# Three elementwise jobs of a linear-attention layer move from GpSimd to VectorE

### What is the reference?

```python
h = _layernorm(x) * (1 + ca) + sa              # the rows' scale and shift
x = x + ga * _L1_attn_ref(h, ...)

def _L1_attn_ref(x, ...):
    h = rmsnorm(x, norm1_w)
    x = x + _gla(h, ...)                       # linear attention in chunks of 64 tokens
    h2 = rmsnorm(x, ffn_norm_w)
    ffn = silu(h2 @ w_gate) * (h2 @ w_up) @ w_down
    return x + ffn
# end of _gla:
    o = rmsnorm(o, gnorm_w) * gate * sigmoid(gate)
    return o.reshape(Bb, Tt, VAL_DIM) @ wo
```

### Which lines change?

GpSimd's four functions and its loop over the steps are removed; VectorE does the same operations between its own, in this order. The waits on semaphores stay with the operations. The rows of a coming batch are scaled and shifted right after they are normed; each unit's low half stands ahead of the next unit's multiplication; the gate is scaled behind the second mask.

```diff
 (GpSimd)
-            def scale_gate(ln, i):
-                pool.wait_ge(ln.silu_done.sem, ln.silu_done.done(i))
...
-                nc.gpsimd.tensor_tensor(g, g, by, ALU.mult).then_inc(ln.gs_done.sem, 1)
-            def scale_rows(ln, i):
...
-            def shift_rows(ln, i):
...
-            def act_low(ln, i, c):
-                pool.wait_ge(ln.fh_done.sem, ln.fh_done.after(i, c + 1))
-                src = ln.t1[:].rearrange("p t d -> p (t d)")[:, (c % 2) * 512:(c % 2 + 1) * 512]
-                nc.gpsimd.tensor_tensor(ln.act[1][:, c % 2, :], src, ln.act[0][:, c % 2, :].bitcast(F32), ALU.subtract).then_inc(ln.fl_done.sem, 1)
-            for now, back, coming, later in steps():
-                if back:
-                    act_low(*back, 0)
-                if coming:
-                    scale_rows(*coming)
-                if back:
-                    act_low(*back, 1)
-                if coming:
-                    shift_rows(*coming)
-                if back:
-                    act_low(*back, 2)
-                if now:
-                    scale_gate(*now)
-                if back:
-                    for c in range(3, ki):
-                        act_low(*back, c)
 (VectorE)
+            def modulated(ln, i):
+                dve.wait_ge(ln.normed.sem, ln.normed.done(i))
+                nc.vector.tensor_tensor(ln.pre[:], ln.pre[:], ln.rows[:, 1:2, :].to_broadcast([P, TILES, D]), ALU.mult).then_inc(ln.scaled.sem, 1)
+                dve.wait_ge(ln.scaled.sem, ln.scaled.done(i))
+                nc.vector.tensor_tensor(ln.pre[:], ln.pre[:], ln.rows[:, 0:1, :].to_broadcast([P, TILES, D]), ALU.add).then_inc(ln.h0_done.sem, 1)
+            def act_low(ln, i, c):
+                dve.wait_ge(ln.fh_done.sem, ln.fh_done.after(i, c + 1))
+                src = ln.t1[:].rearrange("p t d -> p (t d)")[:, (c % 2) * 512:(c % 2 + 1) * 512]
+                low(nc, ln.act[1][:, c % 2, :], src, ln.act[0][:, c % 2, :]).then_inc(ln.fl_done.sem, 1)
+            def scale_gate(ln, i):
+                dve.wait_ge(ln.silu_done.sem, ln.silu_done.done(i))
...
+                nc.vector.tensor_tensor(g, g, by, ALU.mult).then_inc(ln.gs_done.sem, 1)
...
             normed_rows(lanes[1])
+            modulated(lanes[1], 0)
             for now, back, coming, later in steps():
...
                 if coming and back:
                     layer_root(coming[0])
                     normed_rows(coming[0])
+                    modulated(*coming)
                 if back:
+                    act_low(*back, 0)
                     hidden(*back, 1)
                 if now:
                     own_blocks(*now, 1)
                 if back:
+                    act_low(*back, 1)
                     hidden(*back, 2)
                 if now:
                     masked(*now, 1)
+                    scale_gate(*now)
                 if back:
+                    act_low(*back, 2)
                     hidden(*back, 3)
                 if now:
                     states(*now, 1, chunks - 1)
                 if back:
+                    act_low(*back, 3)
                     hidden(*back, 4)
                 if coming:
                     first_root(*coming)
...
                 if back and coming:
+                    act_low(*back, 4)
                     hidden(*back, 5)
+                    act_low(*back, 5)
                 if coming:
                     low_half(*coming, 1)
```

More of the change, by code:

```diff
@@ L1669, in _ @@
             pool.wait_ge(small_loaded, 48)
-            def scale_gate(ln, i):
-                pool.wait_ge(ln.silu_done.sem, ln.silu_done.done(i))
-                g = ln.gs.rearrange("p t n -> p (t n)").rearrange("p (a v) -> p a v", v=hv)
-                by = gnorm[:].rearrange("p (o v) -> p o v", o=1).to_broadcast([P, TILES * heads, hv])
-                nc.gpsimd.tensor_tensor(g, g, by, ALU.mult).then_inc(ln.gs_done.sem, 1)
-            def scale_rows(ln, i):
-                pool.wait_ge(ln.normed.sem, ln.normed.done(i))
-                nc.gpsimd.tensor_tensor(ln.pre[:], ln.pre[:], ln.rows[:, 1:2, :].to_broadcast([P, TILES, D]), ALU.mult).then_inc(ln.scaled.sem, 1)
-            def shift_rows(ln, i):
-                pool.wait_ge(ln.scaled.sem, ln.scaled.done(i))
-                nc.gpsimd.tensor_tensor(ln.pre[:], ln.pre[:], ln.rows[:, 0:1, :].to_broadcast([P, TILES, D]), ALU.add).then_inc(ln.h0_done.sem, 1)
-            def act_low(ln, i, c):
-                pool.wait_ge(ln.fh_done.sem, ln.fh_done.after(i, c + 1))
-                src = ln.t1[:].rearrange("p t d -> p (t d)")[:, (c % 2) * 512:(c % 2 + 1) * 512]
-                nc.gpsimd.tensor_tensor(ln.act[1][:, c % 2, :], src, ln.act[0][:, c % 2, :].bitcast(F32), ALU.subtract).then_inc(ln.fl_done.sem, 1)
-            for now, back, coming, later in steps():
-                if back:
-                    act_low(*back, 0)
-                if coming:
-                    scale_rows(*coming)
-                if back:
-                    act_low(*back, 1)
-                if coming:
-                    shift_rows(*coming)
-                if back:
-                    act_low(*back, 2)
-                if now:
-                    scale_gate(*now)
-                if back:
-                    for c in range(3, ki):
-                        act_low(*back, c)
         @block.tensor
@@ L2075, in normed_rows @@
                 norm_rows(nc, ln.pre, ln.pre, ln.mv, ln_root.root[:, ln.q]).then_inc(ln.normed.sem, 1)
+            def modulated(ln, i):
[9 more added lines that the diff above has]
+                dve.wait_ge(ln.silu_done.sem, ln.silu_done.done(i))
+                g = ln.gs.rearrange("p t n -> p (t n)").rearrange("p (a v) -> p a v", v=hv)
+                by = gnorm[:].rearrange("p (o v) -> p o v", o=1).to_broadcast([P, TILES * heads, hv])
+                nc.vector.tensor_tensor(g, g, by, ALU.mult).then_inc(ln.gs_done.sem, 1)
             def root_norm(ln, out, src, root, done):
```

### What does the profiler show before the change?

How to read it: one execution, slowest core, us unless ns; L and a number is a source line. 1 busy time by engine, 2 the same in 40 slices (tenths; PEclk the granted TensorE clock), 3 DMA queues, 4 the chain that set the end, 5 groups by cost and what they waited for, 6 DMA issues and landing times. The chain is left out here.

```text
span 2622.2 us, 45176 instructions
## 1 busy us (share of the span) xinstructions
PE 2437.6 (93%) x15736; PEld 2126.6 (81%) x15736; DVE 1918.4 (73%) x4702; ACT 1283.9 (49%) x2866; POOL 340.5 (13%) x332
## 2 busy tenths in 40 slices
PE   4999999999999999999998999977999999669997
PEld 2899999999999999999997788865677777558886
DVE  4777777777777777777776787766777775369997
ACT  1555555555555555555554333325545554145552
POOL 4700000000000000000210233321223321110000
PEclk7999999999999999999998999987999999879999
DMA  4411112112121121111311101211000000021111
GB/s 142 143 56 66 57 48 83 48 49 75 55 77 48 49 75 48 66 57 56 107 56 35 35 27 52 67 48 55 31 31 31 31 31 19 27 90 35 53 37 45
DMA packets 82826, 146.97 MB, mean 56 GB/s; under 512 B 6368, under 2 KB 59888, under 8 KB 82304
## 3 DMA queue, kind: packets, MB, share of 16 engines
q1 hardware_dynamic: 79168, 133.62, 14.3%
q0 software_dynamic: 3520, 11.54, 1.4%
HBM read 61.15 MB, written 16.88 MB: 30 GB/s over the span
## 5 line engine op out<-in xcount | busy, mean ns | idle before, releaser
L647 ACT ACTIVATE att_probs<-att_probs,att_neg_top 128x128 f32<-128x128 f32 (+3 forms) x512 | 283.4, 555 | 266.7 <-DVE att_neg_top L736 263.9
L736 DVE CUSTOM_DVE_ANT_0 att_probs<-att_work,keep_causal 128x128 f32<-128x128 f32 (+3 forms) x512 | 227.5, 488 | 73.4 <-PE att_work L66 63.0
L71 DVE TENSOR_TENSOR att_probs_tl<-att_work,att_probs_th 128x384 fp32r<-128x384 f32 (+1 forms) x384 | 206.2, 593 | 4.4 <-ACT att_probs_th L659 4.4
L64 PE MATMUL att_proj<-moef_first_hTh,att_staged 128*128 128x512 f32 x512 | 200.7, 392 | 6.3 <-DVE moef_first_hTl L71 3.9
L66 PE MATMUL att_proj<-moef_first_hTh,att_staged 128*128 128x512 f32 x512 | 202.2, 395 | 0.0
L65 PE MATMUL att_proj<-moef_first_hTl,att_staged 128*128 128x512 f32 x512 | 201.9, 394 | 0.0
L627 ACT ACTIVATE att_qkTh<-att_proj 128x512 fp32r<-128x512 f32 x256 | 148.9, 588 | 86.6 <-PE att_proj L66 86.5
L659 ACT ACTIVATE att_probs_th<-att_work 128x384 fp32r<-128x384 f32 (+1 forms) x384 | 174.1, 532 | 23.6 <-PE att_work L531 23.5
L71 DVE TENSOR_TENSOR att_qkTl<-att_proj,att_qkTh 128x512 fp32r<-128x512 f32 x256 | 165.1, 684 | 18.3 <-ACT att_qkTh L627 18.3
L744 DVE TENSOR_SCALAR att_probs<-att_probs,att_inv_total 128x128 f32<-128x128 f32 (+3 forms) x512 | 170.7, 397 | 4.6
L531 PE MATMUL att_work<-keep_ident,att_probs 128*128 128x128 f32 x1280 | 164.3, 275 | 10.3 <-DVE att_probs L744 10.3
(11 more groups left out here) (437 smaller groups left out, 7229.9 us busy)
## 6 DMA issues: line engine op xcount, KB each, us to landing
att_staged<-moef_arena SPq DMA_DIRECT2D x128, 512.0 KB, 2.9
att_x_in<-in_x_dram SPq DMA_DIRECT2D x8, 512.0 KB, 5.6
att_raw<-in_wqk_dram POOLq DMA_DIRECT2D x16, 256.0 KB, 3.2
att_x_res<-in_x_dram SPq DMA_DIRECT2D x8, 512.0 KB, 4.9
x<-att_raw SPq DMA_DIRECT2D x8, 512.0 KB, 3.2
moe_residual<-x SPq DMA_DIRECT2D x8, 512.0 KB, 4.7
x<-moe_y SPq DMA_DIRECT2D x8, 512.0 KB, 3.3
x<-gla_t SPq DMA_DIRECT2D x8, 512.0 KB, 2.9
```

The source lines that it names most:

```text
L64: nc.tensor.matmul(out, still[0], moving[0], start=start, stop=False, **kw)
L71: return nc.vector.tensor_tensor(out, whole, high.bitcast(F32), ALU.subtract)
L647: nc.scalar.activation(row, row, ACT.Exp, bias=neg_top[:, i:i + 1], scale=-1.0, accum_out=total[:, i:i + 1]).then_inc(exp_done.sem, 1)
L736: nc.vector.tensor_tensor_reduce(out=probs[:, off[i]:off[i + 1]], in0=work[:, bank, col:col + n], in1=keep["causal"][:, S - n:S], scale=-s ...
```

### What were the times without the change?

| | |
|---|---|
| time, median of 3 | 2620.47 us (2620.05 to 2625.42) |
| profiled execution | 2623.8 us, span 2622.2 us |
| TensorE (PE) busy | 2437.6 us, 93% |
| VectorE (DVE) busy | 1918.4 us, 73% |
| ScalarE (ACT) busy | 1283.9 us, 49% |
| GpSimd (POOL) busy | 340.5 us, 13% |
| step from 1888 to 1948 us | PE 55.45, DVE 44.79, ACT 30.70, POOL 14.85 us |

### Faster or slower?

Run time went up by 0.87%.

The kernel is slower: 2642.14 us in the median (2641.6 to 2648.97) against 2620.4 us, a ratio of 1.0087 with a 95% interval of 1.0068 to 1.0106. The profiled execution of the changed kernel took 2648.97 us, 6.8 us above its median; its span is 25.1 us longer than the profiled one of before.

A forecast was written before the change was run, and what follows sets the result against it. It took TensorE, running almost without a gap in a loop of products, silu and VectorE's multiplication, as the bound. Six steps at about 2 us make 12 us, the first step may add 1: 2632 us, range 2623 to 2641.

The forecast's parts named there:

- The direction and the place: Slower (0.74), from scale and shift ahead of the first unit's low half and the second unit's multiplication in linear-attention steps.
- the forecast loss per step, about 2 us: Linear-attention steps with both batches: about 2 us lost in each of six, 12 us together.
- the next products 2.3 us late: TensorE's products after the down products start near 1970.9 us, some 2.3 us late, behind scale, shift and low half.
- 1969.4: Start of the down products, before at 1967.10: rows normed at 1966.3, then 2.4 us scale and shift, 0.6 us low half.
- which leaves about 2 us of it: Later in the step two more stalls vanish while two low halves move before multiplications; about 2 us of delay remains.
- the low halves to cost little: Most of VectorE's subtractions, about 0.69 us per unit, fall where it waits for silu, so they cost little.
- The first step, forecast to add 1 us: Beyond the six steps with both batches, the first step may add 1 us.
- GpSimd's subtraction did block VectorE: A four-column VectorE operation took 1.15 us instead of 0.16 beside it; without it the root ends about 1 us earlier.
- The way to the other side: GpSimd stalls cost VectorE more than shown; with shorter low halves each step gains 1 us, 2613 us; faster 0.09.

### Why was the prediction wrong?

The change put three jobs of GpSimd on VectorE, and the forecast was 2632 us (2623 to 2641); measured were 2642.14 us against 2620.4. The direction and the place were right; the forecast loss per step, about 2 us, was too small.

The main cause: in each of the six steps that have all three batches, VectorE scales and shifts the coming rows, 1.22 and 1.23 us, and makes the first unit's low half, 0.68 us, between two multiplications of the feed-forward part. TensorE's next products in its program order need that low half, so it idles 2.33 us, and in five of the six steps of the profiled execution its clock then fell to 1.2 GHz. With the scale and shift moved to the wait before the next multiplication, and all the same work on VectorE, the kernel took 2623.59 us against 2623.24 us of the kernel before on the same chip.

**The gap.** The prediction followed VectorE's line and had the next products 2.3 us late (its terms add up to 1969.3 us for the down products, where it wrote 1969.4); the trace has TensorE idle for 2.33 us. That the loss comes from where the two operations stand, and not from VectorE's load, is shown by the run that only moved them: VectorE's busy time stayed at 48.9 us per step, and the gap and the loss went away. With the shift alone moved the gap was 1.03 to 1.08 us, and the kernel took 2628.54 us.

**The step that failed: "which leaves about 2 us of it".** The prediction let the delay shrink from 2.3 to 2 us over the rest of the step, as two more blocks of VectorE by GpSimd vanish there, and took the low halves to cost little. The delay grew to about 2.9 us, for the low half of the fourth unit stands behind six recurrences of the states (3.08 us) on VectorE, and TensorE waited another 0.57 us for it. The only step of the changed kernel that kept full clock took 62.67 us against 59.80 us of one before, 2.9 us more.

**The term that was left out: TensorE's clock.** The prediction priced the products behind the gap at their usual speed. For some 3 us soon after the gap the granted clock was 0.50, and matmuls that take 0.39 us took 0.63 us; over 10 us with the gap in them it was 0.83 in five steps and 1.00 in one. Steps with that fall alone took 64.07 to 64.22 us, 1.4 to 1.6 us more than the step without it; one with a second fall, at its start, took 65.03 us. Smaller gaps came with the shift alone moved (1.03 to 1.08 us) and with the scale and shift as the only work moved to VectorE (1.69 to 1.73 us): behind none of these twelve did the clock fall, and the step grew by about the gap. The Trainium skill, "TensorE: Matmul & The Clock Gate", section "HAM oscillation — how this bites in real kernels", describes a kernel whose TensorE waits in every round of its loop, longer than here, and starts again at the lower clock each time. The trace agrees in five of six steps, with the 0.83 above, and not in the remaining one.

**The sum.** In the profiled execution the six steps came to 26.3 us more than before (20.9 us in the first five, 5.4 us in the sixth). Six times 2.9 us of waiting is 17.4 us, which leaves 8.9 us to the clock. By estimate some 7.5 us of that are the five falls behind a gap, at 1.4 to 1.6 us each; the rest fits the falls at a step's start, two here and one before. The first step, forecast to add 1 us, took 65.2 us instead of 66.9 us; the stage also began 1.2 us later, and what follows the six steps took 0.6 us less. That is 25.1 us together, the difference of the spans. The median of the changed kernel is 6.8 us under its profiled execution, and only this one has a trace. Its mean granted clock was 0.964, that of the three other executions 0.968 to 0.969, so the clock probably cost less in them. Six times 2.9 us on top of 2620.4 us would be 2637.8 us, inside the forecast range; how the last 4.3 us to the median come about stays open.

**What was right.** GpSimd's subtraction did block VectorE: a four-column operation of 0.16 us took 1.15 us and ended at 1965.08, with GpSimd's operation ending at 1965.06, and in the six steps after the change no four-column operation of the roots took over 0.17 us. The six recurrences went from 3.99 to 3.08 us. The Trainium skill, "SBUF — State Buffer", section "Who interferes with whom", says that a VectorE instruction with two SBUF inputs contends with a GpSimd instruction that reads SBUF, and that the later one waits until the other is done; the trace agrees, with the 1.15 us above. The way to the other side, a faster kernel through fewer such blocks, did not come true. Even with the gap taken out, by moving the scale and shift, the kernel was only as fast as before (ratio 1.0002, interval 0.9992 to 1.0012): its repeating steps took 60.1 to 60.8 us against 59.6 to 60.3 us, although VectorE had got some 3 us per step back. What made up for them was mostly the stage's first step, 63.7 us against 66.9 us; how much of that is TensorE's clock, which was low in this step in every run, is not shown.

### What carries over to other kernels?

When work moves to another engine, look at each place where it is put for what that engine's next instruction releases; the same 2.45 us per step brought no gap in front of a multiplication that had to wait for silu, and most of the 21.7 us by which the kernel got slower in front of one that TensorE was waiting for. An idle gap of TensorE is to be priced with what comes behind it: here about 1 us cost about 1 us, but 2.3 us cost up to 1.6 us more through the clock, in five cases of six. Putting each low half right ahead of the next multiplication also leaves it behind whatever long work stands there, and TensorE's down products wait for that as well, here 0.57 us per step.

### What was not expected of the hardware?

- A gap of 2.33 us on TensorE was followed by a granted clock of 0.50 in five cases, and by an unchanged one in the remaining case; the gap was the same to 0.01 us (2.32 to 2.33 us). After gaps of 1.03 to 1.08 us (six steps) and of 1.69 to 1.73 us (six steps) it never fell.
- At the start of a step TensorE has two shorter waits close together, 0.9 to 1.2 us and 0.69 us in every kernel here. Behind them the clock fell to 0.50 in 9 of 36 steps, one of six in the kernel before and three of six with the scale and shift moved later on VectorE. What decides it stays open.
- In the first step of the stage, the same 30 us of the span saw a granted clock of 0.62 with the scale and shift back on GpSimd and 0.83 with them moved later on VectorE, and the step took 68.0 and 63.7 us. The 4.3 us between them are as much as one step lost in the changed kernel; how much of them is the clock is not shown.
